# Embedding stage of a fused transformer tower: one normalisation pass in place of two, work staggered over batches, and the attention input scaled and split there

**Trace summary.** How to read it: one execution, slowest core, us unless ns; L and a number is a source line. 1 busy time by engine, 2 the same in 40 slices (tenths; PEclk the granted TensorE clock), 3 DMA queues, 4 the chain that set the end, 5 groups by cost and what they waited for, 6 DMA issues and landing times. The chain is left out here.

```text
span 4344.6 us, 55204 instructions
## 1 busy us (share of the span) xinstructions
PE 3352.8 (77%) x18066; PEld 2491.2 (57%) x18066; DVE 2459.3 (57%) x5565; ACT 1782.4 (41%) x3621; POOL 1962.5 (45%) x2865
## 2 busy tenths in 40 slices
PE   4520798888883569978997499999977765976894
PEld 3420454444541568867886255555546655976794
DVE  5777467777777664434343566666653285336221
ACT  3688257777787522211121133333322221431221
POOL 6546367777776224311010355555532154555223
PEclk8555799999996788758998699999987865985897
DMA  4200100000000420010301200000014301851443
GB/s 103 55 22 19 29 19 19 19 19 19 19 16 15 149 64 15 16 43 23 117 23 45 66 10 13 17 18 13 8 32 146 105 26 56 232 161 46 145 139 95
DMA packets 297896, 238.71 MB, mean 55 GB/s; under 512 B 135048, under 2 KB 260764, under 8 KB 297052
## 3 DMA queue, kind: packets, MB, share of 16 engines
q1 hardware_dynamic: 245410, 180.95, 15.2%
q10 hardware_dynamic: 41456, 32.25, 2.5%
q0 software_dynamic: 10752, 22.03, 1.8%
HBM read 159.97 MB, written 74.76 MB: 54 GB/s over the span
## 5 line engine op out<-in xcount | busy, mean ns | idle before, releaser
L678 ACT ACTIVATE l0a_junk<-l0a_ax,l0a_mid 128x768 bf16<-128x768 f32 x424 | 392.9, 928 | 147.4 <-POOLq L415 125.1
L1247 ACT ACTIVATE l2a_prob<-l2a_ps_s 128x512 f32<-128x512 f32 x384 | 208.6, 596 | 408.6 <-PE l2a_ps_s L1134 408.6
L794 DVE TENSOR_SCALAR_CACHE_REDUCE l0a_junk<-l0a_ax,l0a_mid 128x768 bf16<-128x768 f32 x344 | 335.3, 1008 | 60.9 <-POOLq L415 57.5
L1026 POOL TENSOR_TENSOR l2a_total<-l2a_total,l2a_prob 128x512 f32<-128x512 f32 x192 | 240.8, 1279 | 144.6 <-ACT l2a_prob L1247 144.5
L1295 DVE TENSOR_REDUCE l2a_nmax<-l2a_ps_m 128x1 fp32r<-128x512 f32 x384 | 243.6, 676 | 88.3 <-PE l2a_ps_m L1113 87.2
L761 DVE TENSOR_REDUCE l0a_nmax<-l0a_ps_m 128x2 fp32r<-128x1024 f32 x192 | 234.5, 1221 | 77.4 <-PE l0a_ps_m L534 75.7
L566 PE MATMUL l0a_ps_o<-l0a_prob,l0a_v 128*64 128x512 f32 x768 | 219.3, 651 | 41.9 <-ACT l0a_outT L666 41.9
L389 POOL TENSOR_TENSOR l0a_total<-l0a_total,l0a_prob 128x1024 f32<-128x1024 f32 x96 | 227.7, 2372 | 15.5 <-ACT l0a_prob L659 14.9
L659 ACT ACTIVATE l0a_prob<-l0a_ps_s 128x1024 f32<-128x1024 f32 x192 | 194.1, 1011 | 86.7 <-PE l0a_ps_s L555 86.6
L1026 POOL TENSOR_TENSOR l2a_total<-l2a_prob 128x512 f32<-128x512 f32 x96 | 120.9, 1280 | 227.1 <-ACT l2a_prob L1247 227.1
L1146 PE MATMUL l2a_ps_o<-l2a_prob,l2a_v 128*64 128x512 f32 x768 | 207.2, 619 | 1.3 <-DVE l2a_att L1311 1.0
(11 more groups left out here) (722 smaller groups left out, 9705.1 us busy)
## 6 DMA issues: line engine op xcount, KB each, us to landing
l3m_w<-in_L_attn_W_dram SPq DMA_DIRECT2D x24, 576.0 KB, 4.1
d_l0a_att<-l0a_o SPq DMA_DIRECT2D x8, 1536.0 KB, 5.7
l0o_a<-d_l0a_att SPq DMA_DIRECT2D x7, 1536.0 KB, 7.6
l3m_w<-in_L_attn_W_dram SPq DMA_DIRECT2D x24, 384.0 KB, 4.5
l3m_w<-in_L_attn_W_dram SPq DMA_DIRECT2D x48, 192.0 KB, 5.2
l4m_w<-in_L_ffn_wo_dram SPq DMA_DIRECT2D x16, 576.0 KB, 3.8
l0a_shift<-l0a_nmax SPq DMA_DIRECT2D x384, 0.5 KB, 2.0
d_l_xs<-l1f_zeros ACTq DMA_DIRECT2D x1, 6144.0 KB, 21.2
```

The costliest lines, as they stand in the source:

```text
L678: return act.activation(junk[:, t], ax[:, b % 2, t, :], ACT.Sign, bias=mid[:, b % 2, t:t + 1], scale=-1.0, accum_out=cnt[:, b % 2, t:t + 1])
L794: return dve.tensor_scalar(junk[:, t], ax[:, b % 2, t, :], mid[:, b % 2, t:t + 1], None, ALU.is_ge, ALU.add, accum_out=cnt[:, b % 2, t:t + 1])
L1026: pool.tensor_tensor(to, pr[:, 0, :] if k == 1 else to, pr[:, k, :], ALU.add).then_inc(s_sum, 1)
L1247: act.activation(prob[:, j % 2, head, t, :], ps_s[:, head], ACT.Exp).then_inc(s_p, 1)
```

**Old kernel.**

| what | value |
|---|---|
| median of 3 runs | 4324.05 us (4320.13 to 4347.84) |
| profiled execution, its own time | 4346.4 us |
| its span in the trace | 4344.6 us |
| mean granted TensorE clock | 0.833 |
| batch loop of the embedding stage | to 286 us |
| halvings of groups 1 to 3 | 286 to 419.6 us |
| cuts, transposes, stores | to 438 us |
| first matmul of the attention stage | 450.83 us |
| 700 to 800 us (attention), busy of 100 us | PE 89.49, DVE 77.68, ACT 77.67, POOL 75.11 |

**Computes.**

```python
emb = word_e + seg_e + posi_e + modal_e + delay_e + age_e + npi_e
h = (emb - mean) * rsqrt(var + 1e-12) * ln_gamma + ln_beta        # L0_tok
xn = layernorm(h)                                                 # the tower's own, eps 1e-5
mu, var = mean(xn), mean((xn - mu) ** 2)
xn = (xn - mu) * rsqrt(var + 1e-5) * gamma + beta                 # inside L0_attn
thr = quantile(abs(xn), sparsity, axis=-1)
xs = where(abs(xn) >= thr, xn, 0)
qkv = einsum('bnd,ed->bne', xs, ternary(w_qkv))     # ternary: round(w / s) clipped to -1..1, times s = mean |w|
o = softmax(q @ k.T * 64 ** -0.5) @ v
att = where(abs(o) >= quantile(abs(o), sparsity), o, 0) @ ternary(w_out).T + b_out
h = h + att
```

**Patch.** In the embedding stage the second and third normalisation become one: with variance v of h, the two together multiply by the reciprocal root of v(1 + eps) + eps^2. Its statistics and its application come one turn of the loop after the embedding's own, the gain one turn later on DVE and the offset on POOL, magnitudes and largest value another turn later. The loop has ten turns instead of nine and group 0 begins its halvings one turn and one place later. The weight loads are issued before the index work. After the transposes ACT writes `xh` = s x as FP32R and DVE writes `xl` = s x - xh; both are stored, and the attention stage loads both, without any work on POOL. Where POOL moves an interval, the semaphore is raised by the instruction itself.

```diff
-def sparse_attention_stage(nc, A, name, xT_d, w_d, scale_d, att_d, thr_d, sparsity):
+def sparse_attention_stage(nc, A, name, xh_d, xl_d, w_d, att_d, thr_d, sparsity):
...
                 def load(b):
-                    if b >= 1:
-                        sp.wait_ge(s_xs, 6 * b)
-                    sp.dma_start(xT[:], xT_d[b]).then_inc(s_x, 16)
+                    u = b % 2
+                    if b >= 2:
+                        sp.wait_ge(s_k, NPAIR * (b - 1))
+                        sp.wait_ge(s_v, 8 * (b - 1))
+                    for to, x_d in ((xh, xh_d), (xl, xl_d)):
+                        sp.dma_start(to[:, u].bitcast(F32), x_d[b]).then_inc(s_x[u], 16)
...
-                def split_x(b, step):
...
-                        pool.tensor_scalar(xT[:, k], xT[:, k], scale[0:KP], None, ALU.mult).then_inc(s_xs, 1)
...
-                        pool.tensor_copy(xh[:, u, k], xT[:, k]).then_inc(s_xs, 1)
...
-                        pool.tensor_tensor(xl[:, u, k], xT[:, k], xh[:, u, k].bitcast(F32), ALU.subtract).then_inc(s_xs, 1)
...
                     if i < SPLITS - 1:
-                        c.link(pool.tensor_tensor(mid[:, u], lo[:, u], then[:, u], ALU.add))
-                        pool.sem_inc(s_mid, 1)
+                        pool.tensor_tensor(mid[:, u], lo[:, u], then[:, u], ALU.add).then_inc(s_mid, 1)
...
-                        if (n, g) in STEPS and 1 <= b < B - 1:
-                            split_x(b + 1, STEPS[n, g])
...
 def embedding_stage
-    DVE_SHARE = [1, 4, 4, 5]
+    DVE_SHARE = [1, 4, 4, 4]
...
-            n = 4 * (b - 2) + k - 2
+            n = 4 * (b - 3) + k - 3
...
+                sp.dma_start(wq[:], A["L0_attn_w_qkv"].rearrange("p k n -> p (k n)")).then_inc(s_w, 16)
+                sp.dma_start(wo[:], A["L0_attn_w_out"].rearrange("p k n -> p (k n)")).then_inc(s_w, 16)
                 sp.wait_ge(s_idf, 3)
...
                 for b in range(B):
-                    sp.wait_ge(s_xT, b + 1)
-                    sp.dma_start(xT_d[b], xT[:, b % 2]).then_inc(s_out[b % 2], 16)
+                    sp.wait_ge(s_xh, b + 1)
+                    sp.dma_start(xh_d[b], xh[:, b % 2].bitcast(F32)).then_inc(s_out[b % 2], 16)
+                    sp.wait_ge(s_xl, b + 1)
+                    sp.dma_start(xl_d[b], xl[:, b % 2].bitcast(F32)).then_inc(s_out[b % 2], 16)
...
+                def add_offset(b):
+                    x = y[:, b * TB:(b + 1) * TB]
+                    pool.wait_ge(s_gain, b + 1)
+                    pool.tensor_tensor(x, x, bcast(gba[:, 1:2, :], [P, TB, D]), ALU.add).then_inc(s_in, 1)
...
+                def input_stats(b):
+
+                    stats_of(b, 1, h[:, b % 2], 1.0 + LN_EPS, LN_EPS * LN_EPS)
...
+                def low(b):
+
+                    dve.wait_ge(s_xh, b + 1)
+                    dve.scalar_tensor_tensor(xl[:, b % 2], ps_t[0:KP, b % 2], sc[0:KP, 0, 0:1], xh[:, b % 2].bitcast(F32),
+                                             ALU.mult, ALU.subtract).then_inc(s_xl, 1)
+
...
-                for b in range(B + 1):
+                for b in range(B + 2):
...
+                    if b < B:
+                        embedding_stats(b)
                     if b + 1 < B:
                         reduce_range(b + 1)
...
                     chunk(0)
+                    if 1 <= b <= B:
+                        input_stats(b - 1)
                     if b + 2 < B:
                         arguments(b + 2)
                     if b + 1 < B:
...
                     chunk(1)
                     if b < B:
                         finish_embedding(b)
...
                     chunk(2)
...
+                    if 1 <= b <= B:
+                        apply_gain(b - 1)
+                    if b >= 2:
+                        largest(b - 2)
                     chunk(3)
...
-                    act.activation(xT[:, b % 2], ps_t[0:KP, b % 2], ACT.Copy).then_inc(s_xT, 1)
+                    act.activation(xh[:, b % 2], ps_t[0:KP, b % 2], ACT.Identity, scale=sc[0:KP, 0, 0:1]).then_inc(s_xh, 1)
```

More of the change, by code:

```diff
@@ L266, in sparse_attention_stage @@
         W = st.sb("W", [KP, KC, 3 * INNER], F32R)
-        xT = st.sb("xT", [KP, KC, S])
         xh, xl = (st.sb(n, [KP, 2, KC, S], F32R) for n in ("xh", "xl"))
-        scale = st.sb("scale", [P, 1])
         hq, lq, hk, lk = (st.sb(n, [P, 3, S], F32R) for n in ("hq", "lq", "hk", "lk"))
@@ L289, in sparse_attention_stage @@
         ps_p, ps_m, ps_s, ps_o = (st.ps(n, [P, 2, S]) for n in ("ps_p", "ps_m", "ps_s", "ps_o"))
-        s_w, s_one, s_xs, s_sc = (st.sem(n) for n in ("w", "one", "xs", "sc"))
-        s_x = st.sem("x")
+        s_w, s_one = (st.sem(n) for n in ("w", "one"))
+        s_x = [st.sem(f"x{u}") for u in range(2)]
         s_q, s_qh, s_ql, s_k, s_kh, s_kl = (st.sem(n) for n in ("q", "qh", "ql", "k", "kh", "kl"))
@@ L332, in store_thresholds @@
                     sp.dma_start(thr_d[b + 1], thr[:, b % 2]).then_inc(s_thr[b % 2], 16)
-                sp.dma_start(scale[:], scale_d.partition_broadcast(P)).then_inc(s_sc, 16)
                 load(0)
@@ L360, in _ @@
                 c = Chain(pool, s_up)
-                def split_x(b, step):
[L364 to L368, removed]
-                        pool.tensor_scalar(xT[:, k], xT[:, k], scale[0:KP], None, ALU.mult).then_inc(s_xs, 1)
[L370 to L373, removed]
-                        pool.tensor_copy(xh[:, u, k], xT[:, k]).then_inc(s_xs, 1)
-                    else:
-                        pool.wait_ge(s_xs, 6 * b + 2 * k + 2)
-                        pool.tensor_tensor(xl[:, u, k], xT[:, k], xh[:, u, k].bitcast(F32), ALU.subtract).then_inc(s_xs, 1)
-                STEPS = {(0, 0): ("scale", 0), (1, 0): ("scale", 1), (1, 2): ("low", 0), (2, 0): ("low", 1)}
                 def add_up(j, k):
@@ L435, in _ @@
                 make_identity(pool, c, ident[:]).then_inc(s_one2, 1)
[L436 to L439, removed]
                 pool.wait_ge(s_kept, 1)
@@ L469, in wait_x @@
                 def wait_x(b):
-                    pe.wait_ge(s_xs, 6 * (b + 1))
+                    pe.wait_ge(s_x[b % 2], 32 * (b // 2 + 1))
                 def product(out, cols, u, s_done):
@@ L1611, in _, with embedding_stage @@
                 copy_q(B - 1)
-def embedding_stage(nc, A, h_out, xT_d, wq_d, wo_d, scale_d):
+def embedding_stage(nc, A, h_out, xh_d, xl_d, wq_d, wo_d):
+    LN_EPS = 1e-5
     V_WORD, V_MODAL, V_SEG, V_NPI, V_POS = 8000, 16, 4, 2500, 512
@@ L1645, in embedding_stage @@
         gbe, gba = st.sb("gbe", [P, 2, D]), st.sb("gba", [P, 2, D])
-        stats, mv = st.sb("stats", [P, 3, TB, 6]), st.sb("mv", [P, 3, TB, 2])
-        veps, rstd, nmean, nmr = (st.sb(n, [P, 3, TB]) for n in ("veps", "rstd", "nmean", "nmr"))
+        stats, mv = st.sb("stats", [P, 2, TB, 6]), st.sb("mv", [P, 2, TB, 2])
+        veps, rstd, nmean, nmr = (st.sb(n, [P, 2, TB]) for n in ("veps", "rstd", "nmean", "nmr"))
         mhalf, ident, ones = st.sb("mhalf", [P, TB]), st.sb("ident", [P, P]), st.sb("ones", [P, P])
@@ L1652, in embedding_stage @@
         smax = st.sb("smax", [P, NT])
-        xT = st.sb("xT", [KP, 2, KC, S])
+        xh, xl = (st.sb(n, [KP, 2, KC, S], F32R) for n in ("xh", "xl"))
         ps_e = st.ps("ps_e", [P, 2, TB, 256])
@@ L1657, in embedding_stage @@
         (s_ids, s_tau, s_wb, s_gb, s_sm, s_w, s_one, s_idf, s_st, s_small, s_turned, s_rows, s_arg, s_turns, s_red, s_wave,
-         s_oh, s_e, s_var, s_rstd, s_ap, s_h, s_y, s_abs, s_part, s_tot, s_tern, s_wout, s_kept, s_cut, s_t, s_xT, s_dve,
+         s_oh, s_e, s_h, s_gain, s_in, s_y, s_abs, s_part, s_tot, s_tern, s_wout, s_kept, s_cut, s_t, s_xh, s_xl, s_dve,
          s_pool, s_act, s_ones) = (
             st.sem(n) for n in ("ids", "tau", "wb", "gb", "sm", "w", "one", "idf", "st", "small", "turned", "rows", "arg",
-                                "turns", "red", "wave", "oh", "e", "var", "rstd", "ap", "h", "y", "abs", "part", "tot",
-                                "tern", "wout", "kept", "cut", "t", "xT", "dve", "pool", "act", "ones"))
+                                "turns", "red", "wave", "oh", "e", "h", "gain", "in", "y", "abs", "part", "tot",
+                                "tern", "wout", "kept", "cut", "t", "xh", "xl", "dve", "pool", "act", "ones"))
+        s_var, s_rstd, s_ap = ([st.sem(f"{n}{k}") for k in range(2)] for n in ("var", "rstd", "ap"))
         s_g = [st.sem(f"g{b}") for b in range(2)]
@@ L1698, in _ @@
                 sp.dma_start(small[32:32 + V_MODAL], small_ids[1].partition_broadcast(V_MODAL)).then_inc(s_small, 16)
-                sp.dma_start(wq[:], A["L0_attn_w_qkv"].rearrange("p k n -> p (k n)")).then_inc(s_w, 16)
-                sp.dma_start(wo[:], A["L0_attn_w_out"].rearrange("p k n -> p (k n)")).then_inc(s_w, 16)
                 sp.wait_ge(s_tern, 1)
                 sp.dma_start(wq_d.rearrange("p k n -> p (k n)"), wq[:]).then_inc(s_wout, 16)
-                sp.dma_start(scale_d.unsqueeze(0), sc[0:1, 0, 0:1]).then_inc(s_wout, 16)
```

(138 more changed lines are left out.)

**Forecast.** The prediction took a chain through POOL to pace the attention stage, and PE to wait for the one-hot tile in the embedding stage. Sum: 4324 - 42 + 19 = 4301 us; likeliest 4300 us, range 4268 to 4328 us.

**After the run.** About level: a run takes 0.42% less time than it did.

The kernel after the change takes 4311.48 us (median of 20 runs), the kernel before 4328.03 us in as many. The ratio is 0.9958, with a 95% interval of 0.9943 to 0.9974: 18 us less (11 to 25 us). The profiled executions, one of each kernel, have spans of 4331.3 us against 4344.6 us.

The account below looks back on a forecast made before the run.

Parts of the forecast that it names:

- the embedding side: Embedding stage with groups 1 to 3 and the doubled stores and loads: 19 us slower in sum.
- within 1%: Whole kernel: chance 0.74 of a time within 1%, against 0.22 faster and 0.04 slower by over 1%.
- The two opposite movements: Whole kernel: attention stage 42 us shorter, embedding side 19 us longer.
- a chain of one halving after another: Attention stage: a chain through POOL sets the pace, though no engine is over 90% busy; plain pair 17.20 us.
- the semaphore raised by the instruction: Attention stage: removes a 0.20 us wait per halving, two or three of four on the chain; 0.45 us in 37 pairs, 17 us.
- The split work that left POOL: Attention stage: 5.6 us per batch, 30 us over five and a half batches, less 5 us DMA wait: 25 us gained.
- that store: Attention stage, ahead of the shift loads: rest of the 20.47 us pair stays, and 5 us of DMA wait appears.
- statistics ahead of that tile: Embedding loop: the input's statistics, estimated 2 us, precede the one-hot tile, so the period grows.
- the earlier start: Embedding stage: about 10 us earlier by the weight loads, nearly used up by the last batch; 2 us gained.
- Halvings behind the last batch: Embedding stage, group 0: eleven instead of six, 4.14 us each, bound by ACT's seven counts; 17 us lost.
- Groups 1 to 3: Embedding side: give back 4 us; POOL gets lighter, but ACT has twelve counts per step.
- Hand-over: Between embedding and attention: twice the stores, six low parts and twice the first load cost 8 us.

**Why the prediction was right, and which terms were off.**

**Main cause of the measured gain.** The attention stage became 35.1 us shorter, and the embedding side with its hand-over 21.1 us longer. The balance is 14.0 us in the two traces, and 18 us (11 to 25 us) by the 20 runs of each kernel. The prediction was 4300 us, in the range of 4268 to 4328 us, within 1% the likeliest: the median of 4311.48 us lies in it, on the same side of the kernel before. The two opposite movements were foreseen, but several terms were mis-sized. Part of the closeness is luck: two terms came out some 3 us better than predicted each, one 10 us and one 5 us worse.

**What sets the attention's pace.** The prediction read it as a chain of one halving after another: POOL adds and moves the interval, ACT and DVE count, POOL moves it again, although no engine was busy over 90%. This was right. In the trace before, 2.18 us of split work on POOL (1.57 and 0.61 us) lengthen a pair from 17.20 to 19.40 us, which slack would have absorbed. With nothing but the semaphore raised by the instruction that writes the interval's middle, the plain pair fell from 17.20 to 16.71 us and the stage from 899.3 to 879.1 us. A pair has four halvings, each with a wait of 0.20 us, so some two and a half of them lay on the chain, as the prediction had it. The term was put at 17 us and is 20.2 us. The GPSIMD Engine Reference of the Trainium skill (2.1 Instruction dispatch) says that an instruction's completion gates what waits on its semaphore but doesn't hold back the next POOL instruction. The trace after agrees: in the late halvings of the embedding stage the write of `mid` starts at 418.06 us, lasts 0.20 us, and the next POOL instruction starts at 418.24 us. Before, POOL waited for the write to complete, raised the semaphore by an instruction of its own, and began the next one 0.21 us after the write's end (408.44 us, 0.20 us long, then 408.85 us).

**The split work that left POOL.** This term was put at 25 us and is 15.4 us: with the split moved alone, the stage took 883.9 instead of 899.3 us. Here the prediction failed in size. It took 5.6 us per batch as the price of the split, 2.2 us in each of two pairs and 1.2 us in the third, the one that also meets the store of the previous batch's output. For that store it left 2.1 us of the third pair standing (20.47 less 17.20 less 1.2 us) and 5 us more in all, some 3 us per batch. With the split moved alone a batch takes 107.9 us on the mean of five, and its six plain pairs would take 103.3 us: 4.7 us are left, and the batch was 110.9 us before, so 3.0 us came back and not 5.6. The two pairs fell to 17.2 us as predicted, but the third took 20.3 to 22.4 us without its split work where it had taken 20.2 to 20.5 us with it, and the pair behind it grew as well. Split and wait lay side by side there.

What waits is PE: the small loads of the softmax shift are issued behind the 1.5 MB store, and PE sits idle for them (4.53 us in one batch of the trace after; 26.0 us from 600 to 1250 us, and 18.8 us before). With the store issued behind those loads, and nothing else changed, the long pair fell from 21.30 to 16.71 us and the stage by 32.8 us, which shows the wait and its size. By the traces, most of the delay isn't the store's transfer. SP goes through its instructions in order and stood at the store until DVE had written the last part of `o`. In the trace after, the maxima that the loads carry were complete at 716.86 us, `o` at 721.65 us; the store was issued at 721.68 us and the first load at 722.16 us. For the head pair ahead of it, with no store in front, the first load was issued 0.03 us after its maxima (699.85 and 699.82 us). Behind the store the eight loads also took 6.55 instead of 4.98 us to issue. So of the 5.30 us by which the first load came late, 4.8 us were SP's wait for `o`; no run separated this from the transfer.

The trace before held the answer already: its eighth batch has no split work beside it, and still has a pair of 21.36 us (first adds at 1253.82 and 1275.18 us). A stretch of the same loop in which the work to be removed doesn't occur is the control that was missed. The Trainium skill, in DMA: Bandwidth & Descriptors (Issuing engines are not separate DMA queues), has DMAs of all engines end on the same 16 DMA engines. No run here moved the store to another engine's queue, so whether that would have helped stays open.

**The embedding loop.** PE may start a batch only when DVE has written the one-hot tile; in the trace after it starts 0.10 us later (119.56 and 119.46 us). The prediction said that statistics ahead of that tile lengthen every turn and nearly use up the earlier start. They used up more, and this step failed in sign: the last batch was summed 3.3 us later, not 2 us earlier. The start gained about 7 us (first batch summed near 50.3 instead of 57.5 us) where 10 us were counted on, and seven turns took 205.1 instead of 194.6 us. With the statistics behind the tile, and nothing else changed, the last batch was summed 9.7 us earlier and the attention began 10.2 us earlier. That is 6.4 us earlier than in the kernel before, nearly the whole of the earlier start: the statistics were what lengthened the turns.

**Halvings behind the last batch.** Eleven are begun there instead of six, and DVE reads most of them 4.14 us apart, waiting each time for ACT, which has seven of the eight counts. From the last sum to the last halving it is 49.5 us instead of 33.5 us: 16 us, where 17 us were predicted. This rests on the marks of the two traces; no run changed the number of halvings there.

**Groups 1 to 3.** From the end of group 0's halvings to the cuts it took 127.2 instead of 134.0 us, 6.8 us less against 4 us. From 325 to 425 us ACT is busy all the time, with twelve counts per step; before, it was busy 82.69 of 90 us (325 to 415 us), with eleven. ACT is now the limit of these halvings, as was expected. How much of the 6.8 us is the semaphore and how much the tile given from DVE to ACT wasn't separated.

**Hand-over.** Twice the stores and loads and six low parts cost 8.6 us (31.2 to 39.8 us from the first late cut to the first matmul), predicted 8 us; with the split moved alone it was 7.2 us.

The embedding side thus lost 21.1 us where 19 us were predicted, and the attention stage gained 35.1 us where 42 us were predicted.

**What to carry to other kernels.**

If an engine's extra work lengthens a loop by its own duration, that engine lies on the loop's chain, whatever its busy share; a wait and a separate semaphore instruction on it then cost their length wherever they lie on the chain (here 0.49 us of the 0.80 us in a pair). Before counting a removed delay as gain, find a pass of the same loop without it (a first or last batch) and see what that pass still takes: a second delay may lie under the first. And in an engine that runs in program order, what another engine waits for belongs ahead of what nobody waits for yet; the same holds for small loads and a store on one issuing engine, above all when the store has to wait for its data.

**What the runs showed of the hardware that was not expected.**

The stage behind the output's quantisation (the linear attention of the second block), whose code is the same in every kernel, takes one of two lengths. From its first to its last instruction on `l1a_x` it is 359.1, 361.2 and 361.9 us in the profiles of the kernel before, the kernel after and the one with the one-hot tile first, and 341.3, 341.4 and 340.9 us in those with the semaphore alone, the split alone and the store behind the loads. The windows of the second half of that stage show the granted clock of PE beside it, for the kernel after and for the one with the semaphore alone (after the window: its length, busy time of PE, PEld, DVE, ACT and POOL, then the clock, the DMA share and GB/s):

```profile
1741.00:1922.00 181.00, 160.75 (x913) 144.87 (x908) 70.52 (x153) 34.15 (x66) 46.88 (x41) 0.66 0.03 9
```

```profile
1725.00:1896.00 171.00, 152.12 (x966) 138.59 (x965) 72.76 (x165) 36.38 (x71) 50.19 (x42) 0.75 0.03 10
```

The clock's mean is 0.66 in the long case and 0.75 in the short one, between the levels of 1.2 and 2.4 GHz (0.5 and 1.0 in the rows). The two windows don't hold quite the same work, 913 and 966 matmuls; in the first halves the clock was 0.81 and 0.83. Why the same code gets more or less of the higher level wasn't found. Nor is it shown whether it goes by kernel or by execution, as one execution of each was profiled; the times of a single kernel spread as far (4298.02 to 4325.90 us with the semaphore alone). It matters for reading results: this difference of 20 us is as large as the whole effect of the change, and it probably is why the ratios of the experiments speak of more than the stages that they touched. The lengths of the embedding and attention stages in the traces, which repeat within 1.3 us where nothing was changed, were the better measure here.
